# Redrawing the places of fronts and FFNs among the scan steps of the tail

**Profile.** The page is one execution under the profiler, slowest core; times in us unless marked ns, Lnnn a source line. Parts: engine busy times, 40 slices in busy tenths (PEclk is TensorE's granted clock), DMA queues, the critical chain, the costliest instruction groups (busy, mean ns, idle before and its releaser), DMA issues.

```text
span 2456.3 us, 82995 instructions
## 1 busy us (share of the span) xinstructions
PE 2180.3 (89%) x36016; PEld 1264.4 (51%) x36016; DVE 1921.8 (78%) x3028; ACT 1672.0 (68%) x3550; POOL 1278.0 (52%) x1008
## 2 busy tenths in 40 slices
PE   6689999999999999999999999998788787888777
PEld 3356666666666666666665566665333232323223
DVE  3778888898888788887887788886368788898981
ACT  2668778777878787776776777876556677655522
POOL 0455555554565445543444445543057678867850
PEclk8899999999999999999999999999889999999889
DMA  1000000000000000000000000000171332525400
GB/s 60 23 10 14 14 14 25 14 14 14 25 14 13 14 24 13 20 20 20 20 23 27 27 13 14 14 8 27 51 186 35 94 83 66 133 52 121 103 9 9
DMA packets 49819, 90.80 MB, mean 37 GB/s; under 512 B 7980, under 2 KB 17964, under 8 KB 48944
## 3 DMA queue, kind: packets, MB, share of 16 engines
q1 hardware_dynamic: 49456, 85.50, 13.2%
HBM read 74.71 MB, written 10.76 MB: 35 GB/s over the span
## 4 chain that ended last, share of the span: by engine, by line
PE 57%; DVE 19%; issue 10%; POOL 6%; ACT 6%; DMA 1%; SPq 1%; POOLq 0%; DVEq 0%; ACTq 0%
PE bank L383 8%; PE bank L487 6%; DVE cv L669 5%; PE bank L454 5%; PE bank L620 4%; PE pair L588 4%; PE pair L567 3%; DVE bank L1852 3%; PE pair L582 3%; POOL dBu L2220 3%; PE bank L595 2%; DVE R L760 2%; PE bank L576 2%; PE bank L547 2%; PE bank L423 2%
## 5 line engine op out<-in xcount | busy, mean ns | idle before, releaser
L669 DVE SCALAR_TENSOR_TENSOR cv<-raw,taps,cv 128x1024 f32<-128x1024 f32 x288 | 375.3, 1312 | 20.6 <-ACT cv L923 19.2
L383 PE MATMUL bank<-xn,W 128*128 128x512 f32 x768 | 372.1, 609 | 0.9 <-ACT cv L923 0.9
L2220 POOL TENSOR_TENSOR dBu<-dtu_wide,Bn 128x1024 f32<-128x1024 f32 x128 | 301.6, 2372 | 48.1 <-DVE bank L1852 26.5
L1181 POOL TENSOR_TENSOR R<-kq,gate 128x1024 f32<-128x1024 f32 x32 | 76.7, 2398 | 427.7 <-PE bank L595 408.6
L1204 POOL TENSOR_TENSOR kq<-kq,tot 128x512 f32<-128x512 f32 x128 | 197.5, 1543 | 165.1 <-PE bank L454 165.1
L2106 ACT ACTIVATE bank<-dt_wide,m_A 128x512 f32<-128x512 f32 x256 | 172.5, 687 | 109.4 <-DVE hc L1860 72.3
L383 PEld LDWEIGHTS bank<-xn,W 128*128 128x128 f32 x768 | 136.8, 194 | 121.9 <-issue 119.9
L1206 POOL TENSOR_TENSOR R<-R,tot 128x512 f32<-128x512 f32 x128 | 199.5, 1559 | 0.0
L1085 ACT ACTIVATE vT<-pair 128x128 f32<-128x128 f32 x256 | 70.1, 274 | 147.6 <-PE pair L582 145.4
L922 ACT ACTIVATE raw<-bank 128x512 f32<-128x512 f32 x192 | 115.3, 600 | 78.3 <-PE bank L383 76.3
L454 PE MATMUL bank<-R,kq 128*32 128x64 f32 (+1 forms) x10240 | 134.5, 204 | 25.4 <-DVE DG L769 9.1
(11 more groups left out here) (297 smaller groups left out, 5593.0 us busy)
## 6 DMA issues: line engine op xcount, KB each, us to landing
dt_wide<-ssm_wide SPq DMA_DIRECT2D x60, 256.0 KB, 4.8
dtu_wide<-ssm_wide SPq DMA_DIRECT2D x60, 256.0 KB, 7.9
W<-in_head_w SPq DMA_DIRECT2D x32, 448.0 KB, 4.1
WO<-in_out_w SPq DMA_DIRECT2D x32, 192.0 KB, 2.4
ssm_wide<-hfa SPq DMA_DIRECT2D x8, 512.0 KB, 2.8
ssm_wide<-vc SPq DMA_DIRECT2D x8, 512.0 KB, 2.9
Bn<-ssm_rows SPq DMA_DIRECT2D x64, 64.0 KB, 4.3
Cn<-ssm_rows SPq DMA_DIRECT2D x64, 64.0 KB, 3.4
```

The source lines that it names most:

```text
L383: m = pe.matmul(psum[bank][:, :], w[:, (kind * KT + k) * P:(kind * KT + k + 1) * P], xn[:, k, b, cols], start=k == 0, stop=k == KT - 1)
L669: dve.scalar_tensor_tensor(cv[m % 2][:, :, :], raw[m % 2][:, :, i:i + SEG], taps[:, h, KQV[n], i:i + 1], cv[m % 2][:, :, :], MUL, ADD).the ...
L2220: pool.tensor_tensor(dBu[at % AHEAD][:, :, :], dtu_wide[n % 2][:, half * DT2:(half + 1) * DT2, :], spread(Bn[sg][:, :], 1, DT2), MUL).then ...
```

**Starting point.**

| | us |
|---|---|
| median of three runs | 2458.31 (2455.78 to 2462.28) |
| the profiled execution | 2458.12 |
| its span in the profile | 2456.3 |
| VectorE busy in the span | 1921.8 |
| TensorE busy | 2180.3 |
| ScalarE busy | 1672.0 |
| GpSimd busy | 1278.0 |
| scans on VectorE, first and last start | 1788.8, 2379.1 |

**Computes.**

```python
x = x + attn_a(layernorm(x))    # 16 heads, 128x128 state, gated delta rule over 1024 tokens
x = x + ffn(layernorm(x))       # w_down @ (silu(w_gate @ x) * (w_up @ x)), hidden 1024
x = x + attn_b(layernorm(x))    # selective scan (SSM), 512 channels x 16 states
x = x + ffn(layernorm(x))       # the same weights again

# core of attn_b
dt = softplus(x_ssm[..., -1:] * dt_w[:, 0] + dt_b)
def step(h, inp):
    dA = exp(dt_t[..., None] * A)
    h = dA * h + (dt_t * u_t)[..., None] * B_t[:, None, :]
    y_t = sum(h * C_t[:, None, :], axis=-1) + D_param * u_t
```

**Patch.** It gives new numbers to `FRONT_AT` and `FFN_AT`. The instructions, their number, the buffers and the semaphores stay the same; on each engine, front and FFN steps stand elsewhere among the scan items. Shown are the front of unit 1 and the FFNs 1 and 6; the lists of the fronts of units 2 and 3 and of the other FFNs change in the same manner.

```diff
 FRONT_AT = [
-    [131.24, 132.88, 132.88, 135.2, 135.2, 139.29, 139.29, 141.93, 142.27, 143.65, 143.65, 143.65, 145.56,
-     146.79, 148.18, 155.96, 161.87, 161.87, 161.87, 161.87, 164.57, 164.57, 164.57, 164.57, 164.57, 164.57,
-     165.05, 165.05, 167.14, 167.14, 170.35, 170.35, 170.35, 170.35, 170.74, 170.74, 176.39, 176.39, 176.39,
-     178.21, 180.97, 180.97, 180.97, 184.37],
+    [131.59, 138.11, 138.11, 138.11, 138.11, 140.68, 140.68, 140.68, 143.1, 145.72, 145.72, 145.72, 145.72,
+     145.72, 145.72, 145.72, 145.72, 161.23, 161.23, 161.23, 162.48, 162.48, 166.28, 166.28, 166.28, 166.28,
+     166.28, 166.28, 167.41, 167.41, 167.99, 167.99, 167.99, 171.81, 171.81, 175.18, 176.47, 176.47, 176.47,
+     178.41, 185.47, 185.47, 185.82, 189.61],
...
 FFN_AT = [
-    [-287.48, -227.19, -93.97, -40.72, 107.07, 110.78, 111.8, 114.3, 114.3, 114.3, 116.65, 116.65, 118.55,
-     118.55, 120.67, 120.67, 120.67, 120.67, 124.92, 124.92, 124.92, 124.92, 125.23, 128.21, 131.97, 248.39],
+    [-261.96, -225.75, -149.87, -21.89, 33.95, 100.34, 103.68, 105.15, 105.15, 108.14, 111.71, 114.94, 116.74,
+     116.74, 119.65, 119.65, 120.27, 122.16, 122.16, 124.16, 124.16, 124.16, 127.42, 128.21, 134.6, 562.74],
...
-    [410.49, 412.49, 412.49, 412.57, 413.81, 419.44, 422.83, 427.48, 429.14, 439.92, 447.13, 447.6, 447.6,
-     451.19, 454.13, 454.13, 455.69, 458.71, 467.96, 473.2, 474.33, 475.66, 484.14, 493.75, 501.57, 635.19],
+    [410.92, 421.57, 421.57, 425.89, 426.23, 436.09, 436.09, 440.44, 442.54, 451.75, 451.75, 455.72, 455.72,
+     470.02, 472.29, 472.29, 472.87, 477.0, 477.52, 481.11, 481.11, 481.11, 481.77, 490.89, 499.02, 956.94],
```

**Effect.** New time over old: 0.9957, so close to no change.

The kernel after takes 2447.12 us (2441.38 to 2452.45, five runs) against 2458.31 us (five runs as well). The ratio is 0.9957, with a 95% interval from 0.9943 to 0.9971: 10.6 us less, between 7 and 14. Timed once more beside the later experiments it was 0.9953 (0.9937 to 0.9969). The interval of each is 2 to 4 us to either side, so differences of 5 and 6 us can't be told from each other.

A forecast was written before the change was run, and what follows sets the result against it. The prediction took VectorE to set the pace where the change acts. About -8 us mostly in unit 0, +5 us for front 1 and 0 for units 1 to 3 sum to -3 us: 2455 us, range 2446 to 2466.

The forecast's parts named there:

- VectorE sets the pace in the tail: Where the change acts, the scans end at VectorE's start plus its work plus its idle time; no size given.
- Its work doesn't change, only its idle time: VectorE where the change acts: its work stays the same and only its idle time can change.
- FFN 1 spread out gives 8 us: Unit 0: spreading FFN 1's gate steps and putting items ahead of the last addition, together about -8 us.
- The wait of 3.3 us for the last addition: Unit 0: two more items ahead of the last addition, worth 3 us.
- The exponentials' 8.0 us: Unit 0: late exponentials on ScalarE, held by TensorE behind FFN 1's crowded gate steps; about 4 us expected back.
- The wait for Silu: Unit 0: of Silu's 3.7 us, 1 us expected back from spreading FFN 1's gate steps.
- Front 1's clump costs 5 us net: Front 1, steps 9 to 16 sharing one place, likewise steps 1 to 4: net +5 us.
- The wait ahead of the convolutions: Front 1, between the norm's end and first convolution: VectorE idles about 4 us, where 0.4 us was idle before.
- Units 1 to 3 count 0: Units 1 to 3: steps moved an item or two, clumps of like size; 0, with an uncertainty of several us.
- FFN 7 and the output cost the same in either order: Behind the last scan, FFN 7 and the output stand alone in either order and cost the same.
- FFN 6's late bunch may add waits: Last unit: part of the strongest slower case, with fronts 1 to 3's clumps holding VectorE; about 2467 us in all.
- the forecast terms of unit 0: About -8 us for what goes away, mostly in unit 0, and +5 us net for front 1.

**Why the time fell more than the prediction said.**

The prediction was 2455 us, a sum of -3, with "within 0.3%" as likeliest and a range of 2446 to 2466; the kernel takes 2447.12 us, 0.43% less (0.29 to 0.57), inside the range near its edge. The scans run over four units of 512 tokens, 0 to 3; front n prepares the scan of unit n and stands, like the FFNs, among the scan items of unit n-1. The main cause of the outcome is the new places in units 0 and 2, and the two gains add up: 5.2 us for unit 0's places and 5.9 for all behind them (5.7 for unit 2's alone), 11.6 for the whole change timed beside the first of them, 10.6 in the first timing.

1. **Unit 0, 5.2 us.** This is what the new places of unit 0 alone gave (2455.32 us, ratio 0.9979) when TensorE kept the order that the kernel before and the kernel after both have, the mean of FFN 3's input ahead of front 1's x projection. A plain mixture of the two tables turns that pair round, and then the same places gave nothing (2459.43 us, 1.0001); with all places new and only the pair turned round nearly all of the gain was gone too (2457.21 us, 0.9994). The projection waits for ScalarE's Silu, the mean only for its turn, and VectorE waited 13.0 to 14.2 us for the mean where it stood behind and 7.0 where it stood ahead. The pair is thus a condition of the gain and not a part of it.
2. **Unit 2, 5.7 us.** The new places of front 3, FFN 4 and FFN 5 alone took 2454.65 us (0.9977). All places of the later units gave 5.9 us (2453.09 us, 0.9976), no more within their intervals of 3 us.

What the places changed in these units is read from the profiles. In unit 0 VectorE's operations took 6.6 us less (137.5 to 130.9), almost all of it in front 1's convolutions, which for the most part no longer ran beside GpSimd's products. Its waits inside the unit fell by 3.8 us, and the wait ahead of unit 1's first scan grew by 5.8, from 1.91 us for an exponential to 7.68 us for GpSimd's first product of unit 1: 4.6 us sooner on balance. In unit 2 the operations took 4.2 us less and the waits 1.3. That shorter operations by themselves give time is not shown: with seven convolutions of front 3 moved out of GpSimd's way VectorE's work in unit 2 fell by 2.9 us, and the kernel took 2457.45 us (1.0001).

Point by point:

- *VectorE sets the pace in the tail.* Only in part. The end of the scans moved by 10.1 us and the span by 11.0. But in unit 1 VectorE was busy for 6.3 us more and the unit took 144.1 us as before (144.0), since its waits shrank as much; and at the end of unit 0 VectorE was 10.4 us ahead and got 4.6, as it then waited for front 1's data: in all eleven profiles unit 1's first scan comes 16.0 to 18.3 us behind the issue of front 1's last store. Front 1's last step stands at place 189.61 in the new list and stood at 184.37.
- *Its work doesn't change, only its idle time.* Wrong. The two-input operations of the fronts took 0.75 us by themselves and up to 2.89 us beside a GpSimd operation, and VectorE's busy time fell by 5.7 us in the whole kernel. Front 3's twelve convolutions fell from 12.3 to 8.8 us, front 1's from 15.8 to 9.6. On the other side one norm product of front 2 took 6.07 us in the kernel after.
- *FFN 1 spread out gives 8 us.* The size was near, the account was not. Its row is worth 5.7 us by the runs with and without it and 7.4 by the starts of unit 1. The wait of 3.3 us for the last addition went away as forecast. The exponentials' 8.0 us didn't halve: the gate step ahead of the scan waited 10.5 us for its weights, which landed at 1794 us, and VectorE got one wait of 8.6 us and 1.8 in three others. The wait for Silu grew from 3.7 to 4.2 us and did not shrink by 1. A step moved ahead of its data holds whatever stands behind it.
- *Front 1's clump costs 5 us net.* Its new row together with FFN 2's cost 5.9 us (2464.06 us), but not for the reason given. The wait ahead of the convolutions was 4.68 us (forecast 4), and the shorter convolutions paid for it. What cost was mostly the turned pair, which this run has: where VectorE waited 7.46 us for an exponential in the kernel before, it waited 14.2 for the mean. With the order of the real kernels an estimate from the other runs (8.6 us later at unit 1, less 5.7 to 6.9 for the pair) leaves 2 to 3 us; that was not run. So the 5 was met by luck.
- *Units 1 to 3 count 0.* This is the step that failed most, as unit 2's moves were worth 5.7 us. It was counted by the look of the clumps, not by what stands beside what on other engines. Units 1 and 3 did come to nothing in the kernel after: 0.0 and -0.1 us by the scans' starts.
- *FFN 7 and the output cost the same in either order.* Nearly: what stands behind the last scan grew by 1.7 us. *FFN 6's late bunch may add waits.* It did not: VectorE was idle for 5.0 us in the last unit before and 5.1 after.

That the time lies in the range is thus partly luck: the forecast terms of unit 0 came to -3 where its places gave -5, and the half of the gain that lies in unit 2 was covered by the width alone.

A guess made on the way fell too. In the kernel before VectorE waits 7.46 us for an exponential behind two Silus side by side. With the second Silu three exponentials later the wait was 1.02 us, but a wait of 8.23 us for TensorE took its place, and the kernel took 2461.13 us, no better than the 2458.41 us beside it.

The Trainium skill, page "PSUM — Partial Sum Buffer", section "Engine vs sequencer instructions", says that matmuls start and complete in program order. The trace agrees: in the run with unit 0's new places alone the mean ran at 1917.09 us, right behind the projection that had waited until 1913.56.

**What to carry to other kernels.**

Where several streams are braided into one in-order list per engine, look for operations that are ready but stand behind one that waits, and for a consumer in another engine's list at the same place as its producer. One such crossing cost 5 us here. When a change of order is tested in parts, check first that the mixture has no order that neither whole has: here a tie between two rows made a part look worthless that was worth half the gain.

A wait that was taken away by order alone came back as the next one in both trials here, so measure at the next stage's first item, not at the wait, and look at the end of a stage for what the next one needs: an engine that is early there only waits. When an order changes, compare the durations of VectorE's operations too, not only the idle time.

**What the runs showed of the hardware.**

VectorE's `scalar_tensor_tensor` with two inputs in SBUF, 128 partitions by 512 float32, took 0.75 us in most places and far longer while GpSimd ran a product that reads SBUF. In the eleven profiles of these kernels 71 of the 462 such operations behind the first scan took over 1 us; 70 of them started while an operation of GpSimd with two SBUF inputs had over 0.3 us left to run, and the last one 0.05 us before such an operation started. None of the 391 short ones started so. In the kernel before, the first two convolutions of front 1 on VectorE, and GpSimd in the same stretch:

```profile
1870.23 5.79 DVE L1778 SCALAR_TENSOR_TENSOR xc<-raw,m_taps,xc 128x512 f32<-128x512 f32 x2 [0.40 <-POOL raw L2163]
```

```profile
1870.22 2.34 POOL L2220 TENSOR_TENSOR dBu<-dtu_wide,Bn 128x1024 f32<-128x1024 f32 x1
...
1873.12 2.35 POOL L2220 TENSOR_TENSOR dBu<-dtu_wide,Bn 128x1024 f32<-128x1024 f32 x1
```

They took 2.89 and 2.87 us and ended 0.55 us behind GpSimd's product each time. In the kernel after, front 1's clump falls into a stretch where GpSimd has only small copies and waits itself. In front 2 the opposite happened; VectorE in the kernel after:

```profile
1973.49 6.73 DVE L1768 SCALAR_TENSOR_TENSOR raw<-vc,m_norm,m_rstd 128x512 f32<-128x512 f32 x2
```

GpSimd in the same kernel:

```profile
1972.04 2.37 POOL L2151 TENSOR_TENSOR xT<-xT,vc 128x1024 f32<-128x1024 f32 x1
1974.38 4.63 POOL L2220 TENSOR_TENSOR dBu<-dtu_wide,Bn 128x1024 f32<-128x1024 f32 x2
```

The first of the two norm products took 6.07 us and ended 0.55 us behind the last of three GpSimd operations in a row: it did not get in between them. The scans with one operand in PSUM took 1.19 to 1.29 us, all 256 of them, beside the same GpSimd work. With seven convolutions of front 3 moved ahead of the scan item that sets GpSimd off, all seven took 0.75 us, which shows the cause by an experiment. The Trainium skill, page "SBUF — State Buffer", section "Who interferes with whom", says that a VectorE instruction with two SBUF inputs contends with a GpSimd instruction that reads SBUF, because its second input comes through the read interface that both share. These numbers agree.

TensorE's clock showed in one wait that was followed up: with front 1's Silu three exponentials later, after 4.89 us of waiting the eight matmuls of the projection took 6.00 us at a granted clock of 0.50 for the first part, where they take 3.6 us in the kernel before. Over the whole span the granted clock was 0.965 in the kernel before and 0.959 in the kernel after, so it doesn't explain the gain.
